# A two-layer AdaLN kernel: a new order of work in the second layer's loop, and its LayerNorm moments taken in the routed loop

### Which function is being tuned?

```python
x = L0_attn_x                                   # (8, 1024, 256) float32
...
h = _layernorm(x, axis=-1) * (1 + ca) + sa
x = x + ga * _L0_attn_ref(h, ...)               # 16 heads, softcap, causal
h = _layernorm(x, axis=-1) * (1 + cb) + sb
x = x + gb * _L0_ffn_ref(h, ...)                # the 128 best-scored tokens of 1024 are routed:
                                                # attention and a gated MLP on them, put back
# second layer, with its own sa .. gb
h = _layernorm(x, axis=-1) * (1 + ca) + sa
x = x + ga * _L1_attn_ref(h, ...)
h = _layernorm(x, axis=-1) * (1 + cb) + sb
x = x + gb * _L1_ffn_ref(h, ...)                # 8 experts, top 2; an expert over capacity gives 0

def _L1_attn_ref(x, ...):                       # per batch of 1024 tokens
    xx = jnp.pad(x, ((0, 0), (1, 0), (0, 0)))[:, :-1]
    xk = x * time_mix_k + xx * (1 - time_mix_k) # the same for xv, xr
    k = xk @ Wk.T; v = xv @ Wv.T; sr = sigmoid(xr @ Wr.T)
    # scan over t, per channel: a = ew * a + exp(k) * v, b = ew * b + exp(k)
    # out_t = (eu * exp(k) * v + a) / (eu * exp(k) + b), with a and b of before t
    return (sr * out) @ Wo.T
```

### What does the change do?

The function `mean` is gone. Its statistics and aggregation (`row_stats`, `row_moments`) are now the last back steps of the routed loop on VectorE, for batches 0 to 6, each after the batch's last addition to X; a copy puts the moments into one table for all batches. The inverse roots are taken from the table in three turns (`row_roots`): batch 0 before the routed loop ends, batches 1 to 6 in one chain of 48 columns after it, and batch 7, with its statistics, once in the first turn of the second layer's loop. The application of the LayerNorm on ScalarE (`z_rows`) reads those tables. All the tables of positions, of the routed loop and of the second layer's loop, on TensorE, ScalarE and VectorE, are new; so are the lists that lie between the two loops. In the second layer's loop the output projection, the transposes and the logits of batch b-1 no longer follow each other at the end of TensorE's turn but stand between the projections of batch b, and the reciprocal's second step (`seed`) is a back step. No operation of the second layer is left out, and the work of the routed block is the same. The tables of ScalarE in the routed loop, and the branch for the case that some expert is kept, are changed to match and are not shown.

```diff
-                staggered(pe, [(0.072, gather), (0.368, one_hot_t), (0.386, transpose2(U, "u1T", "u1", 3, 0)), (0.415, qkv), (0.712, scores),
-                               (0.829, exp_transposed(0)), (0.9, exp_transposed(1)), (0.927, exp_transposed(2)),
-                               (0.968, exp_transposed(3))],
-                              [(0.33, heads), (0.385, transpose2(U, "headsT", "heads_out", 1, 0)), (0.3865, attended), (0.431, transpose2(U, "u2T",
-                               "u2", 1, D)), (0.465, hidden), (0.752, processed), (0.856, scattered(0)), (0.912,
-                               scattered(1)), (0.942, scattered(2)), (0.98, scattered(3))],
+                staggered(pe, [(0.034, gather), (0.236, one_hot_t), (0.459, transpose2(U, "u1T", "u1", 3, 0)), (0.56, qkv),
+                           (0.616, scores), (0.745, exp_transposed(0)), (0.787, exp_transposed(1)), (0.808, exp_transposed(2)),
+                           (0.933, exp_transposed(3))],
+                          [(0.107, heads), (0.544, transpose2(U, "headsT", "heads_out", 1, 0)), (0.551, attended), (0.581,
+                           transpose2(U, "u2T", "u2", 1, D)), (0.596, hidden), (0.712, processed), (0.771, scattered(0)),
+                           (0.775, scattered(1)), (0.803, scattered(2)), (0.853, scattered(3))],
...
-                staggered(dve, [(0.005, selected), (0.014, normed(SEL, "sum1", "u1", 0, c_u1)), (0.172, gated_h(1)), (0.225, row_max(0)), (0.318,
-                                row_max(1)), (0.474, row_max(2)), (0.505, row_max(3)), (0.566, gated_h(0)), (0.963,
-                                shifted_h(0))],
-                               [(0.06, heads_out), (0.132, shifted_h(1)), (0.136, xa), (0.143, normed(XA, "sum2", "u2", 1, c_u2)), (0.171,
-                                x_plus_h(0)), (0.205, x_plus_h(1)), (0.221, gated), (0.511, delta), (0.52,
-                                add_x(0)), (0.574, add_x(1)), (0.612, add_x(2)), (0.667, add_x(3))],
-                               [(0.125, one_hot), (0.649, row)],
+                row_stats, row_moments = begin["vector_back"](dve, s)
+                staggered(dve, [(0.005, selected), (0.067, normed(SEL, "sum1", "u1", 0, c_u1)), (0.184, gated_h(0)), (0.21,
+                           shifted_h(0)), (0.457, gated_h(1)), (0.564, x_plus_h(0)), (0.665, row_max(0)), (0.706, row_max(1)),
+                           (0.709, row_max(2)), (0.729, row_max(3))],
+                          [(0.103, heads_out), (0.163, shifted_h(1)), (0.252, xa), (0.268, normed(XA, "sum2", "u2", 1, c_u2)),
+                           (0.327, x_plus_h(1)), (0.605, gated), (0.72, delta), (0.877, add_x(0)), (0.917, add_x(1)), (0.918,
+                           row_stats(0)), (0.965, add_x(2)), (0.976, add_x(3)), (0.991, row_stats(1)), (0.997, row_moments)],
+                          [(0.33, one_hot), (0.412, row)],
...
-        def mean(dve, n, b, sm, links_before):
-            link = Linker(dve, c_ln, b + links_before, 4 + RSQRT_LINKS)
-            if sm is f:
-                dve.wait_ge(f["free"], b + 1)
-            elif not early_batch(b):
-                dve.wait_ge(s["z"], b - 1)
+        def row_stats(x, tiles):
+            for i in tiles:
+                last = nc.vector.bn_stats(ST[0][:, i, :], x[:, i, :])
+            return last.then_inc(s["row_stats"], 1)
+
+        def row_moments(dve, b, count):
             for i in range(NT):
-                last = nc.vector.bn_stats(ST[n][:, i, :], X[:, b * NT + i, :])
-            last.then_inc(c_ln, 1)
-            link.k += 1
-            wait_apart(dve, c_ln, link.before + link.k)
-            for i in range(NT):
-                last = nc.vector.bn_aggr(MV[n][:, i, :], ST[n][:, i, :])
-            link(last)
-            link(nc.vector.tensor_scalar(RL[n][:, 0, :], MV[n][:, :, 1], 1e-5, None, ALU.add))
-            rsqrt(dve, nc, link, RL[n][:, 0, :], RL[n][:, 1, :], RL[n][:, 2, :])
-            link(nc.vector.scalar_tensor_tensor(out=RL[n][:, 3, :], in0=MV[n][:, :, 0], scalar=-1.0,
-                                                in1=RL[n][:, 1, :], op0=ALU.mult, op1=ALU.mult))
-            nc.vector.tensor_copy(RL[n][:, 2, 0:1], RL[n][:, 3, 0:1]).then_inc(sm["mean"], 1)
+                last = nc.vector.bn_aggr(MVB[:, i, :], ST[0][:, i, :])
+            last.then_inc(s["batch_moments"], 1)
+            wait_apart(dve, s["batch_moments"], count)
+            nc.vector.tensor_copy(MV[:, bass.ds(b * NT, NT), :], MVB).then_inc(s["row_moments"], 1)
+
+        def roots(link, cols, root, shift, x, t):
+            link(nc.vector.tensor_scalar(x, MV[:, cols, 1], 1e-5, None, ALU.add))
+            rsqrt(None, nc, link, x, root, t)
+            return nc.vector.scalar_tensor_tensor(out=shift, in0=MV[:, cols, 0], scalar=-1.0, in1=root, op0=ALU.mult, op1=ALU.mult)
+
+        ROOT_LINKS = 1 + RSQRT_LINKS
+
+
+        def row_roots(dve, turn, b0, b1, moments):
+            link = Linker(dve, c_root, turn, ROOT_LINKS)
+            dve.wait_ge(s["row_moments"], moments)
+            cols = slice(b0 * NT, b1 * NT)
+            n = (b1 - b0) * NT
+            roots(link, cols, RSTD[:, cols], NMR[:, cols], ROOT_X[:, 0:n], ROOT_T[:, 0:n]).then_inc(s["shift"], 1)
             link.done()
 
-        def z_rows(act, n, b, sm):
-            act.wait_ge(sm["mean"], b + 1)
-            if sm is s and not early_batch(b):
+        def z_rows(act, n, b):
+            act.wait_ge(s["shift"], 1 + b if early_batch(b) else 3)
+            if not early_batch(b):
                 act.wait_ge(s["gated"], b - 1)
             for i in range(NT):
                 last = nc.scalar.activation(Z[n][:, i, :], X[:, bass.ds(b * NT + i, 1), :].rearrange("p a c -> p (a c)"),
-                                            ACT.Identity, bias=RL[n][:, 3, i:i + 1], scale=RL[n][:, 1, i:i + 1])
-            last.then_inc(sm["z"], 1)
+                                            ACT.Identity, bias=NMR[:, bass.ds(b * NT + i, 1)], scale=RSTD[:, bass.ds(b * NT + i, 1)])
+            last.then_inc(s["z"], 1)
...
-            return [(.40, z_t0), (.50, weights_t), (.99, gate_means)]
+            return [(.05, z_t0), (.57, weights_t), (.99, gate_means)]
+
+        def scalar_ending(act, r):
+            def z0():
+                act.wait_ge(r["x_h"], 2 * (B - 1))
+                z_rows(act, 0, 0)
+
+            return [(.8, z0)]
...
-            return [(.3, mean0), (.31, omc)]
+            return [(.32, omc), (.55, roots0)]
+
+        def vector_back(dve, r):
+            def stats(k):
+                def step(n, b):
+                    wait_apart(dve, r["added"], 4 * b + 8 + 2 * k + 2)
+                    row_stats(X[:, bass.ds(b * NT, NT), :], range(4 * k, 4 * k + 4))
+                return step
+
+            def moments(n, b):
+                wait_apart(dve, s["row_stats"], 2 * b + 2)
+                row_moments(dve, b, b + 1)
+
+
+            def but_the_last(step):
+                return lambda n, b: None if isinstance(b, int) and b == B - 1 else step(n, b)
+
+            return (lambda k: but_the_last(stats(k))), but_the_last(moments)
 
         def vector_steps(dve, r):
+            def roots1():
+                dve.wait_ge(r["z"], 2 * B)
+                row_roots(dve, 1, 1, B - 1, B - 1)
...
-            return [(.45, weights_out), (.46, lambda: mix(dve, 0, 0, 0)), (.47, gates), (.99, gates_centred)]
+            return [(.30, lambda: mix(dve, 0, 0, 0)), (.40, roots1), (.57, weights_out), (.58, gates), (.61, lambda: mix(dve, 1, 0, 0)),
+                    (.99, gates_centred)]
...
-                staggered(pe, [(.05, wo_t), (.1, k(0)), (.2, k(1)), (.3, v(0)), (.4, v(1)), (.6, r(0)), (.7, r(1))],
-                          [(.75, project_out), (.8, x_t), (.85, logits)],
-                          [(.5, lambda n, b: z_t(pe, n, b, s))], begun=True)
+                staggered(pe, [(0.115, wo_t), (0.303, k(0)), (0.345, k(1)), (0.357, v(0)), (0.407, v(1)), (0.448, r(0)), (0.624,
+                           r(1))],
+                          [(0.429, project_out), (0.623, x_t), (0.756, logits)],
+                          [(0.398, lambda n, b: z_t(pe, n, b, s))],
+                          begun=True)
...
-                staggered(act, [(.05, wo_out), (.1, exp_k(0)), (.2, exp_k(1)), (.5, tanh_r(0)), (.55, tanh_r(1)), (.7, root),
-                                (.75, seed)],
-                          [(.8, x_t_out)],
-                          [(.3, z), (.4, h), (.42, lambda n, b: other(act, 0, n, b)), (.44, lambda n, b: other(act, 1, n, b)),
-                           (.6, lambda n, b: other(act, 2, n, b)), (.65, lambda n, b: scale_wo(act, n, b))], begun=True)
+                staggered(act, [(0.029, wo_out), (0.099, exp_k(0)), (0.245, exp_k(1)), (0.49, tanh_r(0)), (0.704, tanh_r(1)),
+                           (0.952, root)],
+                          [(0.042, seed), (0.556, x_t_out)],
```

(83 more changed lines are left out.)

### Where does the old version spend its time?

One profiled execution on the slowest core, in us unless ns is written; L12 is line 12 of the kernel. 1 busy time (PEld: TensorE's weight loads), 2 busy tenths in 40 slices (PEclk: granted clock), 3 DMA queues, 4 the chain that ended last, 5 costly groups with the idle time before them and its releaser, 6 DMA issues. The chain is left out here.

```text
span 1981.9 us, 29909 instructions
## 1 busy us (share of the span) xinstructions
PE 1543.5 (78%) x10326; PEld 890.4 (45%) x10334; DVE 1395.4 (70%) x3110; ACT 1383.5 (70%) x1242; POOL 264.1 (13%) x357
## 2 busy tenths in 40 slices
PE   5549789798797997988977653599998879989873
PEld 4314343343333433433333122488887546555552
DVE  1746668878688687786884143666666799999964
ACT  0069999999999999999999942344453665555520
POOL 0103222223132131231321110000000000000000
PEclk9879999899999998998999886799998998888876
DMA  3400000000000000000000004000000000000000
GB/s 109 148 1 1 1 7 1 2 6 1 2 7 2 7 1 2 6 1 2 7 1 6 1 1 122 11 6 6 11 0 1 0 22 22 21 21 21 21 21 22
DMA packets 34157, 32.40 MB, mean 16 GB/s; under 512 B 2996, under 2 KB 33248, under 8 KB 34016
## 3 DMA queue, kind: packets, MB, share of 16 engines
q1 hardware_dynamic: 34016, 30.54, 5.1%
HBM read 22.05 MB, written 8.49 MB: 15 GB/s over the span
## 5 line engine op out<-in xcount | busy, mean ns | idle before, releaser
L414 ACT ACTIVATE a_TP<-SC 128x2048 f32<-128x2048 f32 x288 | 560.7, 1947 | 131.0 <-PE SC L526 130.9
L420 ACT ACTIVATE a_TP<-a_TP 128x2048 f32<-128x2048 f32 x288 | 572.0, 1988 | 0.0
L548 PE MATMUL OB<-a_TP,a_VA 128*17 128x512 f32 (+3 forms) x3072 | 323.7, 511 | 10.8 <-issue 7.2
L526 PE MATMUL SC<-a_QT,a_KT 64*128 64x512 f16 (+3 forms) x1536 | 181.8, 337 | 159.6 <-ACT a_TP L414 157.7
L389 POOL TENSOR_SCALAR_AFFINE_SELECT a_TP<-a_TP 128x512 f32<-128x512 f32 x256 | 180.2, 722 | 721.0 <-ACT a_TP L420 721.0
L526 PEld LDWEIGHTS SC<-a_QT,a_KT 64*128 64x128 f16 x1536 | 53.0, 96 | 378.8 <-ACT a_TP L414 341.7
L471 PE MATMUL AUX<-a_WQKV,a_HT 128*128 128x512 f32 x256 | 125.2, 615 | 10.9 <-DVE a_VR L714 7.7
L548 PEld LDWEIGHTS OB<-a_TP,a_VA 128*17 128x17 f32 x3072 | 62.6, 97 | 139.7 <-issue 110.4
L803 DVE COPY a_OS<-OB 128x512 f32<-128x512 f32 x64 | 43.9, 686 | 60.3 <-PE OB L548 60.1
L720 DVE COPY a_KT<-AUX 128x1024 f16<-128x1024 f16 x64 | 44.1, 690 | 56.6 <-PE AUX L486 55.7
L486 PE MATMUL AUX<-ident,a_QKS 128*128 128x128 f16 x1024 | 70.7, 224 | 13.0 <-DVE a_VR L714 12.8
(11 more groups left out here) (349 smaller groups left out, 2964.8 us busy)
## 6 DMA issues: line engine op xcount, KB each, us to landing
X<-in_L_attn_x_dram SPq DMA_DIRECT2D x8, 1024.0 KB, 5.6
out_dram<-t_EKV SPq DMA_DIRECT2D x8, 1024.0 KB, 4.4
wmod<-in_L_wmod_dram SPq DMA_DIRECT2D x2, 1536.0 KB, 8.1
r_ROWS<-mod_dram SPq DMA_DIRECT2D x8, 256.0 KB, 4.8
r_N<-in_L_ffn_W_dram SPq DMA_DIRECT2D x2, 640.0 KB
r_GR<-mod_dram SPq DMA_DIRECT2D x8, 128.0 KB, 5.2
a_VR<-mod_dram SPq DMA_DIRECT2D x7, 128.0 KB, 2.8
a_VR<-in_L_ffn_w_router_dram SPq DMA_DIRECT2D x7, 128.0 KB, 3.2
```

The lines of the kernel that those rows point to most:

```text
L414: nc.scalar.activation(TP[:, u % NTP], SC[:], ACT.Tanh, scale=1.0 / (50.0 * DK ** 0.5 * SPLIT_SCALE ** 2)).then_inc(s_th, 1)
L420: nc.scalar.activation(t, t, ACT.Exp, scale=50.0).then_inc(s_ex, 1)
L526: last = nc.tensor.matmul(SC[:, j, at:at + n], KT[rows, pair, i * P:(i + 1) * P], QT[rows, pair, n0:n0 + n], start=True, stop=True)
L548: last = nc.tensor.matmul(OB[m % 2][32 * j:32 * j + DK + 1, to:to + n], VA[:, i, 4 * q + j, :], TP[:, u % NTP, j, at:at + n], start=(i == ...
```

### What were the times without the change?

| | us |
|---|---|
| time, median of 3 runs | 1986.07 |
| lowest and highest run | 1976.52, 1986.78 |
| the profiled execution, its time | 1984.35 |
| its span | 1981.9 |
| PE busy in the span | 1543.5 (78%) |
| DVE busy in the span | 1395.4 (70%) |
| ACT busy in the span | 1383.5 (70%) |

### What happened to the run time?

Faster: a run takes 3.1% less time than it did.

| | before | after |
|---|---|---|
| time, median (us) | 1981.3 | 1920.2 |
| lowest and highest run | 1972.11, 1986.78 | 1914.14, 1923.15 |
| span of the profiled execution | 1981.9 | 1917.8 |

The ratio is 0.9692, 95% interval 0.9643 to 0.9742: the change makes the kernel about 61 us faster (51 to 71 us by the interval). The forecast was 1946 us; the time lies inside its range.

The account below looks back on a forecast made before the run. TensorE (42.30 us busy) and VectorE (43.56) were taken to nearly bound the second layer's 47.25 us turn. Terms -34, -6, -3 and +3 summed to -40 us: 1946 us, between 1915 and 1974.

Parts of the forecast that it names:

- The handover: Second layer's loop, end of TensorE's turn: interleaved projections remove some 4.9 us of waiting and, clock permitting, about 3.5 us more.
- VectorE's relief: Second layer's loop: VectorE loses the moments' statistics, aggregation and small operations, together 6 us a turn, leaving 37.6.
- The turn: Steady turn of the second layer's loop: from 47.25 us to 41.5, with some waits left.
- the forecast -34: Second layer's loop: 6 turns times 5.7 us saved.
- The first turn: Second layer's first turn, 59.68 us with VectorE busy 59.03: loses two sets of moments, gets batch 7's back, -6 us.
- The routed loop: Routed loop: 3.7 us of moved work fits VectorE's idle time; 0 to +1 us on each of seven turns, +3.
- The prediction's rival: Both loops: new orders wait on one another; routed turn of 38 us costs 21, kernel about 1995 us; no separate chance.
- gives back only 3: Rival's second-layer part: the turn stays at 46.5 us, new waits replacing the old, so the loop saves only 3 us.
- The turnover between the loops: Between routed and second layer's loops: steps brought forward, but the long chain of roots added; -3 us.

### Why was the prediction right, and where its sizes were off?

The forecast was 40 us faster, 1946 us, between 1915 and 1974; measured is 1920.2, 61 us faster. The mechanism was right, its gain was put too low, and the time lies 5 us from the range's lower end.

The main cause of the 61 us is the steady turn of the second layer's loop, which fell from 46.6 to 39.0 us; from the first to the last batch's addition that is 314.3 - 265.8 = 48.5 us of the 64.1 by which the profiled executions differ. It takes both halves of the change. TensorE held the old turn, with 41.7 us of work and 4.9 us of waits, and VectorE, with 43.7 us of work, was so near that it would have held it next.

- With the moments moved and the second layer's loop in its old order, VectorE's work fell to 38.4 us and the turn stayed at 46.7; the kernel took 1975.1 us.
- With the second layer's loop in its new order and the moments still in it, at the better of the two places tried, the turn was 45.5, VectorE's 43.6 us of work and 1.9 more; the kernel took 1961.3 us.
- With both it is 39.0, of which VectorE is busy 38.1 and TensorE 37.1. Both nearly bind it: in two of five turns TensorE had no idle time at all, in turns of the same 38.5 us as one in which it was busy 35.65.

**The handover.** The prediction said that other projections between output projection, transposes and logits would take out 4.9 us of waiting and, if the clock did not fall, about 3.5 us more. This was right, and the second part was sized too low. With the old order and nothing but useless matmuls in the two waits (2.7 and 2.2 us), TensorE's useful work fell from 41.8 to 37.4 us a turn, 4.4 us, and the kernel with the moments moved from 1975.1 to 1953.0. The estimate had counted the logits alone; the first projections after them ran at the lower clock too (16 of them took 8.15 us in the kernel before and 7.03 at the full clock). The Trainium skill ("TensorE: Matmul & The Clock Gate", section "Part 1: The HAM clock gate") calls the low clock the default state, which activity releases. The traces agree in part: the clock was 0.50 behind the two waits and 0.92 to 0.96 over turns in which they were filled. But in the kernel after it fell to 0.50 for some 6 us, within the logits and through the first projections behind them, with TensorE busy for the 32 us before. What lowers it there was not tried; two of the five steady turns have a clock of 0.91, and TensorE is busy 38.5 us in them against 35.65 in the one turn at the full clock.

**VectorE's relief.** The prediction took 6 us of moments off 43.6 and had 37.6 left; measured are 38.1. Right; its 6 us count the gaps between the small operations, and VectorE's busy time fell by 5.6.

**The turn.** The prediction's "With some waits left I take 41.5 us" is the step that was most off in size. The new order leaves VectorE idle for 0.9 us of 39.0, so the allowance should have been 1 us and not 4. TensorE's waits did not go altogether either: in three of the five turns it stands about 3 us before a projection until VectorE has copied the logits out, 9.1 us in all, where the two old waits were 25.0. The forecast took 5.75 us from each of six turns (47.25 to 41.5). Measured, the first five lose 38.3 us together, the sixth 9.0 (45.7 to 36.7) and the one after it 1.3: that is the 14 us between the forecast -34 and the measured -48.5.

**The first turn.** Forecast -6, because VectorE was full there; measured 67.0 to 59.1, -7.9. The reason given was not enough: with the moments moved and the old order it stayed at 67.4, with the new order and the moments still in the loop it was 65.0 or 70.5, by their place. It needs both, as the steady turn does.

**The routed loop.** Forecast 0 to +1 us a turn for 3.7 us more of VectorE's work; measured 34.6 and 34.6. The work fits, but only in the new order: with the routed loop in its old order the moments at its end cost 2.5 us a turn, and the kernel took 1967.8 us. The trace shows why: TensorE waits 2.35 us a turn for the heads' output, which stands behind the moments on VectorE. The prediction's rival had this mechanism for the new order as well, and there it did not happen. (The rival's "gives back only 3" would be 4.5 by its own 47.25 and 46.5, six times.)

**The turnover between the loops.** Forecast -3. In the profiled executions the second layer's loop starts 7.8 us sooner, but this is not the change's: three kernels whose code up to there is that of before start it at 1552.5, 1554.6 and 1558.3, four with the changed code at 1550.5, 1556.0, 1556.6 and 1557.9. The means are 1555.1 and 1555.3. Counted from the first of VectorE's reciprocals in the routed loop, which already came 3.5 us sooner in the kernel after, the means to that start are 272.5 and 273.4 us. With one execution of each, no gain is shown there, nor a loss in the routed loop. What the loop from its first addition on and the first turn give, 48.5 + 7.9 = 56 us, lies within the 51 to 71 us of the interval. The forecast's -3 here and +3 for the routed loop are both not seen; they cancel in its sum.

### What carries over to other kernels?

When two engines hold a loop nearly alike, taking work off one does not shorten the turn until the other's waits are gone: here moving the moments left the turn as it was and gave the kernel about 10 us, the new order with the moments still in the loop anything from 21 us faster to 11 us slower depending on where one step stood, and both together 61. Price a short wait of TensorE in a matmul-bound loop by its length and by what the granted clock shows behind it (here 4.9 us and 4.4 more); filling the wait with useless matmuls, kept shorter than the wait, measures the second part by itself. Work moved into another loop is free only if it does not stand ahead of what that loop's busiest engine waits for, and the order of steps has to be made for the new set of work.

### What did the runs show of the hardware?

Two waits of TensorE of 2.7 and 2.2 us, with transposes between them, were followed by logits at a granted clock of 0.50 for 7.0 us; the same matmuls took 3.6 to 5.1 us with the waits filled. In the kernel after, the granted clock was 0.50 from 1699.0 to 1704.8 us though TensorE had been busy without a wait since 1666.8, the 8.4 us up to 1696.2 at the full clock; logits, four transposes and projections ran there. In the same kernel eight projections took 5.37 us behind a wait of 3.00 and again behind one of 3.22 us, 3.67 behind one of 2.85, and 3.60 elsewhere at the full clock. Eight bn_stats of 256 float32 elements each, issued back to back, took 2.7 us together though each is recorded with 0.41. A float32 matmul of 128 columns took 0.23 us, two recorded instructions, and a float32 transpose of the same size 0.11 to 0.12.
